# Scan, norms, order of the experts, cost table, and first passes held back while rows wait, in a decoder layer on eight cores

## The chip, the cores and the metric

The kernel runs on the 8 cores of one Trainium2 chip. The metric is the time of one execution in microseconds (us), set by the slowest core. A core has TensorE (PE in the profile, weight loads PEld), VectorE (DVE), ScalarE (ACT), GpSimd (POOL) and SyncE (SP, which issues DMAs). Each engine runs its own list of instructions in order, and they wait for each other through semaphores.

## The reference

One decoder layer, in float32, for x of 4 x 1024 x 256 and a context of 4 x 154 x 256. What is computed, shortened:

```python
def mamba(x):                                   # x = layernorm(x), then an rmsnorm inside
    x_in, z = split(rmsnorm(x) @ in_proj_w)     # 256 -> 2 x 512
    x_in = silu(x_in)
    a_mod = sigmoid(x_in @ A_proj_w + A_proj_b)
    B_in, C_in = x_in @ B_proj_w, x_in @ C_proj_w              # 16 states
    h[t] = a_mod[t] * a_base * h[t-1] + B_in[t] * x_in[t]      # over 1024 steps
    y[t] = h[t] . C_in[t]
    return residual + ((y + D * x_in) * silu(z)) @ out_proj_w
x = x + mamba(layernorm(x))
x = x + cross_attention(layernorm(x), context)   # 16 heads of 16, 154 keys
h = layernorm(x)                                 # the last block takes h in place of x
a = causal_attention(layernorm(h)) + h           # 16 heads of 16
h2 = layernorm(a)
w = softmax over the two largest of (h2 @ Wr + br)            # 8 experts
moe = sum_e w_e * (gelu(h2 @ e_w1[e] + e_b1[e]) @ e_w2[e] + e_b2[e])
x = x + moe + a
```

## The kernel before, in words

Two cores share one of the four batches. An even core has the role EARLIER (names begin with `early_`), an odd core LATER (`late_`). The early one scans three quarters of 256 tokens and owns 5 tiles of 128 tokens; the late one scans all four quarters and owns 3 tiles, the last ones, which attend to the most keys. Nothing passes between cores. The work runs in this order on each:

1. The scan, by quarter q (jobs named `m_...`). VectorE makes the norms' scales (`m_stats`, `m_norm1`, `m_norm2`, with a power on GpSimd between them). TensorE projects (`m_in`, `m_z`, `m_A`, `m_bc`). VectorE turns the decays into products over chunks of 8 tokens (`m_decay`: tiles F, F7, zx, kappa, P7) and folds z and D in (`m_fold`). The chunks' states are made for two of four channel groups at a time (p = 0, 1): `m_U` evicts TensorE's product into V, `m_scan` runs over the 32 chunks, `m_H` multiplies by kappa into J, `m_J` turns J on TensorE and ScalarE evicts it into JT, and `m_y` multiplies JT with C. VectorE multiplies the result into F and adds D * x_in * z. `m_out` is the output projection of a quarter.
2. Cross attention in units of four heads. A first pass makes the scores (L1579) and VectorE their maxima (L2291). The negated maxima (`neg`, L2310) are turned into rows by matmuls (`neg_rows`, L1595), which ScalarE evicts (L1885). A second pass makes the scores again with the row added (L1610), ScalarE takes exponentials (L1897), and `pv` multiplies with the values (L1632).
3. Causal self attention, in the same manner, after a join (`s_start`, `s_norm1`, `s_norm2`, ...) with two norms one inside the other.
4. The experts. A join makes h2 and the logits; `route` and `w_turn` the weights; then up steps (L1724), a gelu on ScalarE (L1937), its product with the tokens' shares on VectorE (`mid`, L2470 and L2472), and down steps (L1740), for 8 experts. Their weights arrive in pieces that ScalarE (L1926) and GpSimd (L2593) split into a high and a low part.

The order is not written by hand. When the program is built, the class `Plan` runs each stream of jobs as a generator against a clock for each engine, whose prices are the tables `WORK_US`, `PE_US` and `OUT_US`, and appends each job to `plan.items` when its turn comes. Streams have priorities (`STREAMS`: read, join, rows, end, first, second, mixture). TensorE's results go to six of the eight PSUM banks, which `fill` hands out. Every engine then emits the items of its own kinds in that order. So a price changes the program only by the order.

Before some jobs, TensorE runs filler matmuls of an identity (L1757), whose results nobody reads. Their number ahead of each job is in two tables, `EARLIER_FILLS` (241 matmuls) and `LATER_FILLS` (250):

```python
            for kind, *at in plan.items:
                if kind in does:
                    if (kind, *at) in share.fills:
                        fill_idle((kind, *at))
                    does[kind](*at)
```

## Time and profile before

| | |
|---|---|
| median of 3 runs | 636.63 us (634.04, 636.63, 637.83) |
| the profiled execution | 633.24 us, slowest core's span 629.3 us (core 4) |
| spans of the early cores 0, 2, 4, 6 | 627.9, 629.1, 629.3, 627.5 us; mean granted clock 0.965, 0.962, 0.957, 0.965 |
| spans of the late cores 1, 3, 5, 7 | 624.9, 619.8, 619.2, 622.9 us; clock 0.925, 0.938, 0.938, 0.935 |
| busy on core 4 | PE 566.3 us (90%), PEld 440.1, DVE 413.0 (66%), ACT 252.3 (40%), POOL 174.6 (28%) |

The profile is of one execution and shows its slowest core, 4. The span runs from a core's first instruction to its last; the execution's time is a little longer than the longest span. The clock is the share of full speed that TensorE was granted. TensorE's busy time holds the fillers too, 58.6 us in 220 recorded matmuls, so its 90% is not 90% of needed work.

### The profile page before, as it was taken

The page shows a single profiled execution, that of the slowest core. Times are in us where ns is not written, and L with a number is a line of the kernel's source. Part 1 is how long each engine was busy: PE and PEld are TensorE (multiplying, and loading weights), DVE is VectorE, ACT ScalarE, POOL GpSimd, SP SyncE. Part 2 cuts the span into 40 slices and gives each one's busy share as a digit, 9 for nine tenths or more (in the row PEclk, how much of TensorE's full clock was granted, in tenths as well). Part 3 has the DMA queues.
Part 4 walks back from the last instruction along what each step waited for, and adds up shares of the span by engine and source line. Part 5 has one row for each costly group of instructions (what it writes and reads, how often), then busy time and mean ns, then how long its engine had stood idle before and what let it go on. Part 6 is the DMA issues. An engine that isn't in the chain of part 4 may idle for free.

```text
span 629.3 us, 9793 instructions; the slowest of 8 cores (619.2 to 629.3 us)
## 1 busy us (share of the span) xinstructions
PE 566.3 (90%) x3759; PEld 440.1 (70%) x3780; DVE 413.0 (66%) x873; ACT 252.3 (40%) x491; POOL 174.6 (28%) x148
## 2 busy tenths in 40 slices
PE   7999799989777898878887978998999999999997
PEld 2768578556432454554543645997999999999996
DVE  5796888778560657683857651686666665657654
ACT  2432132002037364117351557455544444444751
POOL 1452031113160001200000001463643333344880
PEclk9999999989957889999898887999999999999999
DMA  7302000000440120442022101333432324242650
GB/s 237 78 15 51 1 1 1 1 0 20 122 147 19 26 51 27 123 114 69 17 76 57 58 29 34 97 114 112 133 116 55 119 56 135 69 89 72 216 174 21
DMA packets 42530, 46.45 MB, mean 74 GB/s; under 512 B 8729, under 2 KB 32620, under 8 KB 42476
## 3 DMA queue, kind: packets, MB, share of 16 engines
q1 hardware_dynamic: 42479, 45.78, 25.3%
q8 instruction: 31, 0.51, 0.3%
q14 instruction: 20, 0.16, 0.1%
HBM read 41.90 MB, written 3.86 MB: 73 GB/s over the span
## 4 chain that ended last, share of the span: by engine, by line
PE 59%; DVE 20%; ACT 5%; issue 3%; POOL 1%; DMA 0%; DVEq 0%; POOLq 0%
PE early_PS L1740 18%; PE early_PS L1724 17%; DVE early_mx L2291 4%; PE early_PS L1632 3%; PE early_PS L1610 3%; PE early_PS L1757 3%; DVE early_oT L2320 2%; PE early_PS L1316 2%; PE early_PS L1478 2%; ACT early_qs L1885 2%; PE early_PS L1579 1%; PE early_PS L1463 1%; PE early_PS L1643 1%; DVE early_V L2204 1%; DVE early_J L2216 1%
## 5 line engine op out<-in xcount | busy, mean ns | idle before, releaser
L2593 POOL TENSOR_TENSOR early_w<-early_w_in,early_w 128x512 fp32r<-128x512 f32 x96 | 123.2, 1293 | 173.3 <-ACT early_w L1926 172.9
L1740 PE MATMUL early_PS<-early_mid,early_w 128*128 128x384 f32 (+1 forms) x768 | 129.4, 311 | 1.4 <-DVE early_mid L2472 1.4
L1724 PE MATMUL early_PS<-early_h,early_w 128*128 128x384 f32 (+1 forms) x768 | 128.9, 310 | 0.6 <-DVE early_totals L2489 0.6
L1740 PEld LDWEIGHTS early_PS<-early_mid,early_w 128*128 128x128 f32 x768 | 116.0, 191 | 2.3 <-DVE early_mid L2472 1.7
L1724 PEld LDWEIGHTS early_PS<-early_h,early_w 128*128 128x128 f32 x768 | 115.8, 189 | 2.2 <-issue 1.2
L2470 DVE CAST early_mid<-early_PS 128x384 fp32r<-128x384 f32 (+1 forms) x96 | 57.7, 601 | 88.4 <-ACT early_PS L1937 88.3
L1937 ACT ACTIVATE early_PS<-early_PS,early_eb 128x384 f32<-128x384 f32 (+1 forms) x128 | 61.5, 500 | 113.0 <-PE early_PS L1724 112.7
L2291 DVE TENSOR_REDUCE early_mx<-early_PS 128x2 f32<-128x308 f32 (+5 forms) x104 | 55.2, 581 | 35.3 <-PE early_PS L1579 20.0
L1757 PE MATMUL early_PS<-early_ident_bf 128*128 128x512 bf16 x220 | 58.6, 410 | 18.8 <-DVE early_mx L2291 11.1
L1897 ACT ACTIVATE early_pt<-early_PS 77x384 f32<-77x384 f32 (+5 forms) x136 | 57.5, 490 | 42.4 <-PE early_PS L1610 22.4
L1926 ACT CAST early_w<-early_w_in 128x512 fp32r<-128x512 f32 x96 | 58.5, 616 | 13.2 <-DMA early_w_in<-in_L_ffn_e_w 12.7
L2472 DVE TENSOR_TENSOR early_mid<-early_PS,early_mid 128x384 fp32r<-128x384 f32 (+1 forms) x96 | 57.8, 602 | 3.3
L1757 PEld LDWEIGHTS early_PS<-early_ident_bf 128*128 128x128 bf16 x241 | 23.9, 103 | 44.8 <-DVE early_mx L2291 11.4
L2521 POOL TENSOR_TENSOR early_sc<-early_sc,early_half 128x3 f32<-128x3 f32 (+1 forms) x8 | 6.6, 830 | 155.2 <-DVE early_sc L2396 71.9
L1610 PE MATMUL early_PS<-early_qs,early_keys 99*128 99x256 bf16 (+4 forms) x192 | 42.3, 311 | 6.4 <-ACT early_qs L1885 4.0
L1610 PEld LDWEIGHTS early_PS<-early_qs,early_keys 99*128 99x128 bf16 (+1 forms) x192 | 19.5, 113 | 26.1 <-issue 8.1
L1579 PE MATMUL early_PS<-early_keys,early_qs 96*128 96x154 bf16 (+3 forms) x208 | 34.1, 275 | 4.0 <-DVE early_mx L2291 2.6
L1579 PEld LDWEIGHTS early_PS<-early_keys,early_qs 96*128 96x128 bf16 x208 | 18.7, 107 | 19.9 <-issue 8.3
L1885 ACT CAST early_qs<-early_PS 3x768 bf16<-3x768 f32 (+1 forms) x24 | 20.1, 862 | 30.4 <-PE early_PS L1595 30.3
L2557 POOL TENSOR_TENSOR early_W<-early_P,early_w_mamba 128x512 f32<-128x512 f32 x12 | 16.0, 1356 | 30.9 <-DVE early_V L2204 30.9
L2320 DVE RECIPROCAL early_oT<-early_PS 128x384 f32<-128x384 f32 (+1 forms) x8 | 17.3, 2157 | 10.6 <-PE early_PS L1643 10.6
L1632 PE MATMUL early_PS<-early_pt,early_va_or_context 128*17 128x256 f32 (+5 forms) x256 | 20.5, 397 | 3.7 <-ACT early_pt L1897 3.6
(256 smaller groups left out, 744.1 us busy)
## 6 DMA issues: line engine op xcount, KB each, us to landing
...
```

The source lines that it names most:

```text
L1579: m = nc.tensor.matmul(banks(use)[:, base + c0:base + c1], queries(s, n, slice(0, ROWS))[:, j, t * P:(t + 1) * P], keys(s, n, j, c0, c1)[0 ...
L1610: m = nc.tensor.matmul(banks(use)[0:ksz, base + a:base + w], keys(s, n, j, k0, k0 + ksz)[0:STACKED], queries(s, n, slice(0, STACKED))[:, j ...
L1724: m = nc.tensor.matmul(banks(use)[:, i * w:(i + 1) * w], w1[:, load % 2, k, a, f * P:(f + 1) * P], h2[:, k, bb, c0:c0 + w], start=(k == 0 ...
L1740: m = nc.tensor.matmul(banks(use)[:, k * stride:k * stride + w], w2[:, load % W2S, f, a, k * P:(k + 1) * P], mid[:, n % (LAG + 1), bb, i * ...
L1757: nc.tensor.matmul(PS[:, use.bank, :], ident_bf[:], ident_bf[:, 0:1].to_broadcast([P, BANK]), start=True, stop=True)
L1897: nc.scalar.activation(pt[0:ksz, index % PTS, j0 % 2:j0 % 2 + per, a:w], banks(use)[0:ksz, 0:per * w].rearrange("p (j k) -> p j k", j=per) ...
L1926: nc.scalar.copy(piece_to(load, i, 0), piece_from(load, i)).then_inc(hi_made, 1)
L1937: m = nc.scalar.activation(part, part, ACT.Gelu, bias=eb1[:, e, f:f + 1])
L2291: nc.vector.tensor_reduce(mx[:, unit(s, n) % 2, t, j0:j0 + per], src, AX.X, ALU.max).then_inc(evicted["dve"], 1)
L2470: middle.step(nc.vector.tensor_copy(hi, gelu))
L2472: nc.vector.tensor_tensor(lo, gelu, hi.bitcast(F32), ALU.subtract).then_inc(evicted["dve"], 1)
L2593: nc.gpsimd.tensor_tensor(piece_to(load, i, 1), piece_from(load, i), piece_to(load, i, 0).bitcast(F32), ALU.subtract).then_inc(lo_made, 1)
```

## The change

It has five parts.

*Scan.* J is no longer V times kappa. kappa is multiplied into the tile by which `m_U` evicts (F7 becomes K7, scaled by LIFT = 2^64), and into the carry. `m_H` becomes a copy on ScalarE. V and zx have two buffers. D * x_in * z is no longer made and added by VectorE: `m_y` adds one matmul with a diagonal matrix of D for each channel group.

```diff
+            def m_H(q, p):
+                I = group(q, p)
+                act.wait_ge(scanned, I + 1)
+                if I >= 1:
+                    wait_full("m_J", *group_at(I - 1))
+                nc.scalar.copy(J[:].rearrange("p h k (n c) -> p (k n) h c", n=N),
+                               V33[:, I % 2, :, 0:NC].rearrange("p s (h c) -> p s h c", c=CL)).then_inc(j_made, 1)
...
-                nc.vector.tensor_tensor(flat(P7[:, s]), flat(kappa[:, s]), f7, ALU.mult).then_inc(p7_made, 1)
+                own.step(nc.vector.scalar_tensor_tensor(K7[:, s, :, 0:NC - 1], F7[:, s, :, 0:NC - 1], LIFT,
+                                                        kappa[:, s, :, 1:NC], ALU.mult, ALU.mult))
+                nc.vector.tensor_scalar(K7[:, s, :, NC - 1], F7[:, s, :, NC - 1], LIFT, None, ALU.mult).then_inc(k7_made, 1)
...
-                if stage == 0:
-                    own.step(nc.vector.tensor_tensor(flat(F2[:, s]), flat(F2[:, s]), flat(z2[:, s]), ALU.mult))
-                    return
...
-                for c in range(KI):
-                    m = nc.vector.scalar_tensor_tensor(xin2[:, s, c, :], xin2[:, s, c, :], w_m["Dw"][:, c:c + 1],
-                                                       z2[:, s, c, :], ALU.mult, ALU.mult)
-                m.then_inc(folded, 1)
+                nc.vector.tensor_tensor(flat(F2[:, s]), flat(F2[:, s]), flat(z2[:, s]), ALU.mult).then_inc(folded, 1)
...
-                        m = nc.tensor.matmul(banks(use)[:, at:at + P], zT[:, t, d0:d0 + P],
-                                             Gm[:, t, :], start=False, stop=True, skip_group_check=True)
+                        nc.tensor.matmul(banks(use)[:, at:at + P], zT[:, t, d0:d0 + P],
+                                         Gm[:, t, :], start=False, stop=False, skip_group_check=True)
+                    m = nc.tensor.matmul(banks(use)[:, k * TQ:(k + 1) * TQ], diag_D[:, p * KP + k, :],
+                                         zx[:, q % 2, p * KP + k, :], start=False, stop=True, skip_group_check=True)
...
-                for k in range(KP):
-                    m = nc.vector.tensor_tensor(
-                        J[:, k].rearrange("p h (n c) -> p n h c", n=N),
-                        v.rearrange("p (k n) c -> p k n c", k=KP)[:, k, :, 0:NC].rearrange(
-                            "p n (h c) -> p n h c", c=CL),
-                        kappa[:, s, p * KP + k, :].rearrange("p (h c) -> p h c", c=CL).unsqueeze(1).to_broadcast(
-                            [P, N, TQ // HALF, CL]), ALU.mult)
-                m.then_inc(j_made, 1)
...
-                wait_evicted(dve, "m_y", q, p)
-                nc.vector.tensor_tensor(F, F, flat(xin2[:, q % 2, ks_, :]), ALU.add).then_inc(yz_made, 1)
```

*Norms.* The scales of two norms, one inside the other, come from one power on GpSimd. `m_norm1`, `m_norm2` become `m_norm`, and `s_norm1`, `s_norm2` become `s_norm`.

```diff
-            def second_norm(sc, moments):
-                own.step(nc.vector.tensor_tensor(sc[:, 3], sc[:, 0], sc[:, 0], ALU.mult))
-                own.settle()
-                own.step(nc.vector.tensor_tensor(sc[:, 3], sc[:, 3], moments[:, :, 1], ALU.mult))
-                own.settle()
+            def both_norms(sc, moments, eps, made):
+                own.step(nc.vector.tensor_scalar(sc[:, 3], moments[:, :, 1], 1.0 + eps, eps * 1e-5, ALU.mult, ALU.add))
+                nc.vector.tensor_scalar(sc[:, 2], moments[:, :, 1], 1e-5, None, ALU.add).then_inc(made, 1)
```

*Experts' order.* An up step may be planned once its h2 is made; only a job's share waits for the end of the mixture's join.

```diff
-                need = share.mixed(share.half_of_job(job)) + 1
-                yield 0.0, lambda: max(self.room(), 0.0 if self.done["mixture"] >= need else NEVER)
+                half = share.mixed(share.half_of_job(job))
+                yield 0.0, lambda: max(self.room(), self.h2_ready.get(half, NEVER))
                 if n == share.starts[job + 1] - 1:
+                    yield 0.0, self.after_done(("mixture", half + 1))
                     self.add("share", job)
```

*Table.* The prices are others (of `PE_US` two lines are shown), and both tables of fillers go. In their place the planner puts fillers where its own clock sees TensorE idle.

```diff
-PE_US = {"o_bias": 0.9, "m_turn": 0.32, "m_in": 6.12, "m_z": 1.7, "m_bc": 3.06, "m_A": 7.82, "m_rep": 1.26, "m_G": 0.4, "m_zT": 0.43,
+PE_US = {"o_bias": 0.9, "m_turn": 0.5, "m_in": 3.6, "m_z": 3.1, "m_bc": 1.45, "m_A": 5.9, "m_rep": 1.3, "m_G": 0.6, "m_zT": 1.0,
...
+    def stay_busy(self, start, free, *key):
+
+        idle = start - self.pe_end
+        if self.spare and idle >= IDLE:
+            self.items.insert(-1, ("busy", int((idle - SLACK) / FILL), None))
+        elif self.warm and free <= self.pe_end - SLACK and idle >= IDLE:
+            self.items.insert(-1, ("busy", int((idle - SLACK) / FILL), key))
```

IDLE is 0.9, SLACK 0.5, FILL 0.225. `warm` and `spare` are set behind the first quarter's m_A, and `spare` (fillers in a bank that the plan does not hand out) ends with the first `pv`. It comes to 167 fillers on an early core and 287 on a late one.

*First passes.* A group of a first pass takes no PSUM bank while a unit's maxima are made and its rows are not.

```diff
-            yield 0.0, lambda: self.room(size)
+            yield 0.0, lambda: NEVER if self.rows_due() else self.room(size)
...
+    def rows_due(self):
+
+        unit = self.share.order[self.done["rows"]] if self.done["rows"] < len(self.share.order) else None
+        return self.rows_ready.get(unit, NEVER) <= self.clock.at["pe"] + ROWS_AHEAD
```

What this does to the programs, at three places. First TensorE on an early core in quarter 1, from m_zT (the turning of zx) to J. Before:

```order
L1424 MATMUL early_PS<-early_ident,early_zx 128x128 x8
L1757 MATMUL early_PS<-early_ident_bf 128x512 x2
L1414 MATMUL early_PS<-early_bcs_BG_CG 128x128 x2
L1437 MATMUL early_PS<-early_BU,early_zT 128x16x16 x8
L1324 MATMUL early_PS<-early_xin_parts,early_w_A_parts 128x256 x48
L1449 MATMUL early_PS<-early_ident,early_J 128x128 x8
L1324 MATMUL early_PS<-early_xin_parts,early_w_bc_parts 32x256 x12
L1463 MATMUL early_PS<-early_CJ,early_JT 128x64 x2
L1467 MATMUL early_PS<-early_Gm,early_zT 128x128
```

After (lines have moved by 3 to 7):

```order
L1427 MATMUL early_PS<-early_ident,early_zx 128x128 x8
L1327 MATMUL early_PS<-early_xin_parts,early_w_A_parts 128x256 x48
L1417 MATMUL early_PS<-early_bcs_BG_CG 128x128 x2
L1440 MATMUL early_PS<-early_BU,early_zT 128x16x16 x8
L1327 MATMUL early_PS<-early_xin_parts,early_w_bc_parts 32x256 x12
L1763 MATMUL early_PS<-early_ident_bf 128x512 x12
L1452 MATMUL early_PS<-early_ident,early_J 128x128 x8
L1763 MATMUL early_PS<-early_ident_bf 128x512 x5
L1467 MATMUL early_PS<-early_CJ,early_JT 128x64 x2
```

m_A of the next quarter (L1324, now L1327) has moved ahead of m_G (L1414, now L1417) and m_U (L1437, now L1440), and fillers stand on both sides of the turning of J.

Second, TensorE on an early core at the start of cross attention: first passes (L1579, now L1586), fillers (L1757, now L1763), rows (L1595, now L1602), second passes (L1610, now L1617). Before:

```order
L1579 MATMUL early_PS<-early_keys,early_qs 128x154 x18
L1757 MATMUL early_PS<-early_ident_bf 128x512 x4
L1579 MATMUL early_PS<-early_keys,early_qs 128x154 x6
L1757 MATMUL early_PS<-early_ident_bf 128x512 x2
L1579 MATMUL early_PS<-early_keys,early_qs 128x154 x12
L1757 MATMUL early_PS<-early_ident_bf 128x512 x21
L1595 MATMUL early_PS<-early_ident_bf,early_neg 3x128 x12
L1757 MATMUL early_PS<-early_ident_bf 128x512 x2
L1595 MATMUL early_PS<-early_ident_bf,early_neg 3x128 x12
L1610 MATMUL early_PS<-early_qs,early_keys 77x384 x2
```

After:

```order
L1586 MATMUL early_PS<-early_keys,early_qs 128x154 x14
L1763 MATMUL early_PS<-early_ident_bf 128x512 x3
L1586 MATMUL early_PS<-early_keys,early_qs 128x154 x8
L1763 MATMUL early_PS<-early_ident_bf 128x512 x8
L1602 MATMUL early_PS<-early_ident_bf,early_neg 3x128 x12
L1586 MATMUL early_PS<-early_keys,early_qs 128x154 x8
L1617 MATMUL early_PS<-early_qs,early_keys 77x384
L1602 MATMUL early_PS<-early_ident_bf,early_neg 3x128 x6
L1617 MATMUL early_PS<-early_qs,early_keys 77x384 x4
L1602 MATMUL early_PS<-early_ident_bf,early_neg 3x128 x6
```

Before, three units' first passes and 27 fillers stand ahead of unit 0's rows; after, unit 0's 12 matmuls, ten of unit 1's 12 and 11 fillers do.

Third, TensorE on a late core at the join of the experts: logits (L1677 and L1678, now L1684 and L1685), w_turn (L1687, now L1694), e_bias (L1697, now L1704), up (L1724, now L1731), down (L1740, now L1747). Before:

```order
L1677 MATMUL late_PS<-late_Wr,late_xT 128x8 x2
L1678 MATMUL late_PS<-late_bcs_BG_CG 128x8
L1757 MATMUL late_PS<-late_ident_bf 128x512 x7
L1687 MATMUL late_PS<-late_ident,late_WT 8x128 x3
L1697 MATMUL late_PS<-late_bcs_BG_CG 128x256 x3
L1724 MATMUL late_PS<-late_h,late_w 128x384 x18
L1740 MATMUL late_PS<-late_mid,late_w 128x384 x6
```

After:

```order
L1684 MATMUL late_PS<-late_Wr,late_xT 128x8 x2
L1685 MATMUL late_PS<-late_bcs_BG_CG 128x8
L1731 MATMUL late_PS<-late_h,late_w 128x384 x18
L1747 MATMUL late_PS<-late_mid,late_w 128x384 x6
L1694 MATMUL late_PS<-late_ident,late_WT 8x128 x3
L1731 MATMUL late_PS<-late_h,late_w 128x384 x6
L1747 MATMUL late_PS<-late_mid,late_w 128x384 x6
L1704 MATMUL late_PS<-late_bcs_BG_CG 128x256 x3
```

Three up steps and one down now stand ahead of w_turn, and the fillers are gone from here.

## Rows read from the trace of the kernel before

One execution, times in us from the start of the core's span; the number after an x counts instructions.

**Rows 1.** Busy by stage, core 4: PE, PEld, DVE, ACT, POOL; PEclk, DMA, GB/s.
```profile
0.00:162.00 162.00, 145.29 (x799) 106.09 (x811) 124.82 (x278) 35.60 (x57) 40.73 (x38) 0.99 0.16 43
162.00:207.00 45.00, 34.07 (x181) 15.69 (x181) 18.36 (x47) 18.90 (x36) 12.34 (x11) 0.73 0.31 88
207.00:391.00 184.00, 154.46 (x1193) 90.53 (x1198) 118.21 (x271) 86.09 (x180) 10.48 (x13) 0.93 0.20 57
391.00:624.00 233.00, 230.85 (x1585) 227.16 (x1585) 149.42 (x275) 111.68 (x219) 111.09 (x87) 1.00 0.36 106
```

**Rows 2.** Of the fillers (L1757) alone: PE, PEld busy; PEclk, DMA, GB/s.
```profile
0.00:162.00 162.00, 27.45 (x116) 12.27 (x128) 0.99 0.16 43
162.00:207.00 45.00, 12.80 (x42) 4.48 (x41) 0.73 0.31 88
207.00:391.00 184.00, 17.27 (x60) 6.75 (x67) 0.93 0.20 57
```

**Rows 3.** Groups by line, core 4, scan stage: busy, mean ns | idle before.
```profile
L2216 DVE TENSOR_TENSOR early_J<-early_V,early_kappa 128x512 f32<-128x512 f32 x12 | 12.0, 1041 | 0.1
...
L2166 DVE SCALAR_TENSOR_TENSOR early_xin<-early_xin,early_w_mamba,early_z 128x256 f32<-128x256 f32 x12 | 6.5, 602 | 0.1
...
L2233 DVE TENSOR_TENSOR early_F<-early_F,early_xin 128x512 f32<-128x512 f32 x6 | 4.5, 757 | 0.2
...
L2110 DVE TENSOR_SCALAR early_decay<-early_decay 128x1024 f32<-128x1024 f32 x3 | 2.1, 688 | 0.0
...
L1851 ACT COPY early_JT<-early_PS 128x1024 f32<-128x1024 f32 x6 | 6.1, 1016 | 31.1 <-PE early_PS L1449 31.1
```

**Rows 4.** Timeline, core 4, VectorE: start, us, what, xcount [idle <-releaser].
```profile
70.07 1.29 DVE L2216 TENSOR_TENSOR early_J<-early_V,early_kappa 128x512 f32<-128x512 f32 x2
```

**Rows 5.** Timeline, core 4, TensorE, scan stage.
```profile
48.25 6.01 PE L1324 MATMUL early_PS<-early_xin_parts,early_w_A_parts 128*128 128x256 f32 x48
...
157.42 3.73 PE L1478 MATMUL early_PS<-early_w_mamba,early_F 128*128 128x256 f32 x16 [0.17 <-DVE early_F L2233]
```

**Rows 6.** Timeline, core 4, start of the program.
```profile
2.81 8.99 PE L1301 MATMUL early_PS<-early_half 128*8 128x512 f32 x14 [2.81 <-POOL early_half L2515]
...
25.43 1.57 ACT L1830 ACTIVATE early_decay<-early_PS,early_w_mamba 128x256 f32<-128x256 f32 x4 [4.33 <-PE early_PS L1316]
```

**Rows 7.** Timeline, core 4, start of cross attention.
```profile
174.77 0.18 DVE L2310 TENSOR_TENSOR early_neg<-early_mx_rest,early_neg 128x12 bf16<-128x12 f32 x1
...
180.27 0.62 ACT L1926 CAST early_w<-early_w_in 128x512 fp32r<-128x512 f32 x1 [0.78 <-DMA early_w_in<-in_L_ffn_e_w]
...
182.10 6.62 PE L1757 MATMUL early_PS<-early_ident_bf 128*128 128x512 bf16 x21 [3.77 <-DVE early_mx L2291]
...
189.18 1.49 ACT L1885 CAST early_qs<-early_PS 3x768 bf16<-3x768 f32 x2 [4.84 <-PE early_PS L1595]
...
191.33 0.52 PE L1610 MATMUL early_PS<-early_qs,early_keys 99*77 99x384 bf16 x2
```

**Rows 8.** Timeline, core 4, VectorE, a join of self attention.
```profile
263.47 0.16 DVE L2032 TENSOR_TENSOR early_sc<-early_sc 128x2 f32<-128x2 f32 x1 [2.70 <-POOL early_sc L2521]
...
265.04 0.73 DVE L2039 TENSOR_SCALAR early_tokens<-early_X,early_mv,early_sc 128x256 f32<-128x256 f32 x2
```

**Rows 9.** Timeline, core 1 (late), join of the experts.
```profile
475.26 2.01 PE L1757 MATMUL late_PS<-late_ident_bf 128*128 128x512 bf16 x7
...
476.60 1.28 ACT L1937 ACT_TABLE_LOAD   x1
...
479.58 2.92 PE L1697 MATMUL late_PS<-late_bcs_BG_CG 8*128 8x256 f32 x6 [0.64 <-DVE late_bcs_BG_CG L2453]
...
482.43 5.37 PE L1724 MATMUL late_PS<-late_h,late_w 128*128 128x384 f32 x18
...
487.64 1.21 PE L1740 MATMUL late_PS<-late_mid,late_w 128*128 128x384 f32 x6
...
488.69 1.20 PE L1724 MATMUL late_PS<-late_h,late_w 128*128 128x384 f32 x6
```

243 lines of the change are left out of this document (115 added, 128 removed).

## The prediction

> **What bounds the kernel now.** I read the spans of the eight cores first, then busy time by stage, then the filler matmuls in the same stages, and last the timelines of the places that the change touches. The profiled execution took 633.24 us; its slowest core spans 629.3 us, so 3.9 us lie around the span. The slowest core is an early one; the slowest late core spans 624.9 us. So the end is set by an early core as long as it gains less than 4 us more than the late ones.
>
> The early core in four stages is in [rows 1]. In the scan stage (0 to 162 us) VectorE is busy 124.8 of 162 us and TensorE 145.3, but 27.5 us of those are fillers [rows 2]. In 162 to 207 TensorE has 34.1 us of work, 12.8 of it fillers, at a granted clock of 0.73 of full speed: this stretch is the worst used of all. In 207 to 391 it stands idle 29.5 us and runs 17.3 us of fillers, clock 0.93. From 391 on TensorE is busy 230.9 of 233 us at clock 1.00: the experts' tail has a fixed length, and all gain must come from ahead of it.
>
> **The scan part (early core, 3 quarters).** The multiplication into J leaves VectorE (12.0 us in 12 instructions), the D fold goes (6.5 us), the addition to F goes (4.5 us) [rows 3]. That is 23.0 us of VectorE. Each quarter gets one small instruction more for K7, about 0.4 us going by the instructions on 128 x 128 nearby: 22 us net. This is the upper bound; it would need VectorE to be on the path all the time, and it is idle 37 of 162 us. On the path from one quarter's decay to its m_out I count:
> - J: the copy of 1024 elements on ScalarE takes 1.0 us by the nearest row, the eviction of the same size into JT [rows 3]. On VectorE a pair took 1.29 us at 70.07 [rows 4]. Six such pairs are 7.7 of the 12.0 us, so 4.3 us of slowing goes, and the rest is even: the 0.3 us gained by each copy pays the hop to another engine. -4.3.
> - The fold stands between zx and m_rep: -6.5.
> - The addition is on the path at the second y of a quarter: 3 x 0.75 = -2.2.
> - V is double, so the second m_U need not wait for J: one J a quarter, 3 x 1.29 = -3.9.
> - The product with diag_D: 12 matmuls of 256 columns. m_out has 8 of these, 16 rows, in 3.73 us [rows 5], so 0.47 us each: +5.6, all at the end of a y that VectorE waits for.
> - In quarter 1 the order now has m_A of the next quarter (48 rows, 6.01 us in [rows 5]) between m_zT and m_G. In quarter 0 it stood there already. +6.0.
>
> Sum -5.3; I take -5, so that the last m_out, at 157.4 now [rows 5], starts at about 152.5. Bounds: -22 (VectorE alone decides) and +8 (the matmuls and m_A cost in full 11.6 us, only the slowed J's are won back).
>
> One rule speaks against this step. The Trainium skill (ScalarE: Activation LUTs, Rules for kernel authors) puts mul and add on VectorE, not ScalarE, and gives an ACTIVATE on a [128, N] tile 186 ns + 0.833 N ns (What ACT_TABLE_LOAD costs), 1.04 us for our 1024. The copy's nearest row agrees with its figure, 1.02 us [rows 3]. An instruction on VectorE with one source of 1024 took 0.69 us [rows 3], so by the rule a copy there would be 0.35 us shorter on the path, 2 us over six; but it would hold VectorE 4.1 us more. I follow the rows: ScalarE is idle 126 of the 162 us.
>
> The edits at the head of the program cost and bring nothing: the first norm loses a round trip over GpSimd, about 1.5 us, but what it feeds stands behind TensorE's warming matmuls, which end only at 11.8 us [rows 6]; the making of diag_D (four activations, some 1.2 us) falls into an idle time of ScalarE of 4.33 us, ahead of 25.43 [rows 6]. If that cover were gone it would cost 1.2 us.
>
> **No first pass while rows wait.** The maxima of unit 0 are ready at 174.95, but the matmuls that turn them into rows run at 188.7, behind the first passes of units 1 and 2, 3.77 us of idling and 21 fillers (6.62 us) [rows 7]. Upper bound 10.4 us. In the new order 11 fillers and five of the six groups of unit 1 stand ahead. But ScalarE's queue holds five weight casts ahead of the eviction; the fifth started at 180.27 [rows 7], so two evictions (1.49 us for two) end near 182.4 and the second pass starts at about 184, against 191.33. -7 (from -10.4 to 0, if the passes postponed come back on the path).
>
> **Norms.** In the join of self attention the second half's waits cost from 263.47 to 265.04, a second GpSimd round trip and three small instructions [rows 8]. These 1.57 us go; the one pow is now twice as wide, 0.3 us. -1.3 (from -1.6 to 0). The other half's norm runs beside attention: 0.
>
> **Experts' order.** On the early core the order has seven up steps, not eight, ahead of the last output projection. A step of up or down lasts 1.04 us (from start to start in [rows 9]): at most 2 x 1.04 = +2.1 if attention were no shorter for it; I take +1. On the late core it is worth more. There the logits end at 475.26 and the first down starts at 487.64, 12.4 us, in which w_turn (half of its 1.7 us between the fillers and e_bias's wait), e_bias and three up steps need 0.8 + 1.6 + 3.1 = 5.5 us at full clock [rows 9]. The 6.9 us left go, less two table loads of 1.28 us [rows 9] since the route's exponential now stands between two gelus: -4.3.
>
> **The rest of attention.** New planner costs reorder 207 to 391 on the early core, where 46.8 us are idle or filler [rows 1, 2]. -8 (a sixth of it) to +6 (units out of step with their fetches); nothing here says which, so I take -1.
>
> **The sum.** Early core: -5 - 7 - 1.3 + 1 - 1 = -13.3, so 633.24 - 13.3 = 619.9 us. Late core: its four quarters bring 5 x 4/3 = 6.7, two norms 2.6, the order 4.3, with 1 for the rest 14.6 us: 624.9 + 3.9 - 14.6 = 614.2, below the early one. The median of the runs shown is 636.63, 3.4 us above the profiled execution; the same ratio (0.979) gives 623.2. Between the two I forecast 621 us.
>
> **Rivals.**
> 1. VectorE was the bound of the scan after all. For it: VectorE 77% busy with TensorE's work there padded by fillers. Against: it stands idle 37 us of that stage [rows 1], and diag_D lengthens TensorE's part, for which it then waits. Scan -18, the rest as above -8, rest of attention -4: 603 us.
> 2. The gain is eaten where it arises. The diagonal products and the early m_A take 11.6 us, and unit 0's second pass is followed by first passes that have only been moved, so scan 0, rows -2, norms -1: 630 to 636 us, no change; say 634.
> 3. Slower: TensorE's clock. Fillers that need no planned bank stop at the first product with the values; afterwards they come only where the planner's costs see 0.9 us of idling with a free bank. The clock was 0.73 in 162 to 207 [rows 1], where TensorE had waited 3.77 us at one place [rows 7] and then for maxima and exponentials; and 18 up rows took 5.37 us, when six take 1.04 behind them and 18 so 3.1 [rows 9]. If 207 to 391 fell from 0.93 to 0.73, its 137 us of real matmuls would take 137 x (0.93/0.73 - 1) = 37 us more. From half of it on the path, 18 us, it outweighs the rest: 638 to 645, say 641. For it: the late cores' mean clock is already 0.925 to 0.938, the early ones' 0.957 to 0.965. Against: the planner places about as many fillers as before there. The Trainium skill (TensorE: Matmul & The Clock Gate, HAM oscillation) has the same mechanism: idle gaps throttle the array, and the work after them runs at half speed. By that rule, the trace agrees (0.73), rival 3 is real wherever gaps stay open.
> 4. The change doesn't do what it says: some row units still wait behind first passes, because the rule looks at the planner's clock. Then -3 for -7: 625, inside my range.
>
> **How the numbers follow.** Forecast (gain of 8 to 20 us, rival 4 in it) 0.64; rival 1 0.15; rival 2 0.12; rival 3 0.06; 0.03 for gains between 3 and 8. The forecast's own range is 613 to 628. To hold 8 in 10 it reaches half into rivals 1 and 2: 606 to 633. A measurement of this kernel tells about 0.5% (3.2 us) from no change. Faster 0.64 + 0.15 + 0.03 + a little of rival 2 = 0.84; same 0.10; slower 0.06.
>
> **What would show it.** Right: m_out of the last quarter starts near 152.5 on an early core; J's copies on ScalarE near 1.0 us; y some 0.9 us longer; unit 0's second pass 12 to 13 us earlier than 191.3; one pow per self join; on the late core the first down within 7 us of the logits; the tail as long as before; an early core slowest. Wrong: a last m_out later than 156 or earlier than 145; a clock under 0.85 in 207 to 391; row units behind first passes; a late core slowest.

## Result: 639.75 us, slower by 0.55%

The changed kernel takes 639.75 us (median of 20 runs), the kernel before 636.94 in as many. The ratio is 1.0055, 95% interval 1.0033 to 1.0076: clear of the noise, and small. I had forecast 621 us and faster. The profiled execution took 639.77 us. The lines of its page on span, busy time and the chain that ended last (core 3):

```profile
span 638.4 us, 8496 instructions; the slowest of 8 cores (606.5 to 638.4 us)
...
PE 571.7 (90%) x3260; PEld 393.0 (62%) x3260; DVE 389.6 (61%) x768; ACT 247.3 (39%) x470; POOL 138.8 (22%) x113
...
PE 53%; DVE 19%; ACT 4%; issue 2%; DMA 1%; POOL 1%; DVEq 0%
```

The chain now names `late_` tiles: the slowest core is a late one. The spans and clocks of all eight:

```profile
core 0: 612.9 us, clock 0.947
core 1: 637.1 us, clock 0.933
core 2: 614.6 us, clock 0.947
core 3: 638.4 us, clock 0.930
core 4: 610.7 us, clock 0.950
core 5: 634.5 us, clock 0.935
core 6: 606.5 us, clock 0.963
core 7: 633.2 us, clock 0.943
```

The four early cores (even) span 606.5 to 614.6 us, where they had 627.5 to 629.3. The forecast for them was 616. The four late ones span 633.2 to 638.4, where they had 619.2 to 624.9; the forecast was 610. So the forecast for the early cores came true in size (by luck, as the terms below show), and the late ones went the other way by as much. In some executions the cores 0 to 3 or 4 to 7 show a lower clock and longer spans, whatever the kernel (where e9 to e12 ran, the cores 0 to 3), and the ratios and spans below leave these out.

Where it went, by stage. Each number is the median of four cores, in us, from the starts of matmuls in the timelines of one profiled execution (m_out marks a quarter's end; the 4th and the last `spread` mark the ends of cross and self attention):

| stage | early before | after | late before | after |
|---|---|---|---|---|
| start to first m_out | 78.4 | 76.8 | 86.5 | 88.5 |
| quarter 1 | 37.1 | 41.3 | 37.1 | 41.3 |
| quarter 2 | 41.2 | 32.3 | 47.5 | 44.0 |
| quarter 3 | | | 33.1 | 39.8 |
| last m_out to 4th spread | 91.7 | 92.2 | 103.3 | 113.0 |
| 4th to last spread | 148.0 | 134.8 | 147.3 | 146.2 |
| last spread to first down | (within) | (within) | 29.3 | 21.7 |
| to last down (early: from the last spread) | 226.2 | 228.6 | 130.6 | 134.8 |

The first row is not read as a result: it differs by up to 7 us between the cores of one run (early cores here: 74.8 to 81.5). The quarters behind it repeat to 0.1 us from core to core, with two exceptions (core 4 before, quarter 2: 42.3; core 1 after, quarter 3: 38.8), which makes single places readable.

**Quarter 1, both roles: +4.2.** TensorE on core 1, then VectorE:

```profile
104.18 1.09 PE L1427 MATMUL late_PS<-late_ident,late_zx 128*128 128x128 f32 x8
105.03 6.00 PE L1327 MATMUL late_PS<-late_xin_parts,late_w_A_parts 128*128 128x256 f32 x48
110.96 0.71 PE L1417 MATMUL late_PS<-late_bcs_BG_CG 16*128 16x128 f32 x4
```

```profile
105.78 0.41 DVE L2114 TENSOR_TENSOR late_bcs_BG_CG<-late_PS,late_gC 16x256 f32<-16x256 f32 x1
111.70 0.50 DVE L2187 COPY_PREDICATED late_Gm<-late_gmask,late_PS 128x128 f32<-128x128 int32 x2 [5.51 <-PE late_PS L1417]
```

m_A of the next quarter (L1327, 6.00 us) runs between m_zT and m_G. VectorE's part of what m_G and m_U need was there at 106.19, and ScalarE's (the eviction of zT, L1863) at 106.32. VectorE waits 5.51 us.

**Quarter 3 of the late cores: +6.7.** VectorE, GpSimd and TensorE on core 1:

```profile
181.93 1.23 DVE L2172 TENSOR_TENSOR late_zx<-late_zx,late_xin 128x1024 f32<-128x1024 f32 x1
183.08 0.83 DVE L1292 CAST late_parts<-late_full 128x512 bf16<-128x512 f32 x1
183.94 1.52 DVE L1294 TENSOR_TENSOR late_full<-late_full,late_parts 128x512 f32<-128x512 f32 x1
185.50 0.72 DVE L1296 CAST late_parts<-late_full 128x512 bf16<-128x512 f32 x1
186.25 1.52 DVE L1298 TENSOR_TENSOR late_parts<-late_full,late_parts 128x512 bf16<-128x512 f32 x1
187.70 2.07 DVE L2180 TENSOR_TENSOR late_F<-late_F,late_z 128x1024 f32<-128x1024 f32 x1
```

```profile
182.66 0.97 POOL L1292 CAST late_parts<-late_full 128x512 bf16<-128x512 f32 x1 [21.12 <-ACT late_full L1893]
...
187.19 3.48 POOL L2552 TENSOR_TENSOR late_W<-late_K,late_w_mamba 128x512 f32<-128x512 f32 x2
```

```profile
185.85 1.69 PE L1763 MATMUL late_PS<-late_ident_bf 128*128 128x512 bf16 x7
192.33 1.22 PE L1417 MATMUL late_PS<-late_bcs_BG_CG 16*128 16x128 f32 x4 [4.80 <-DVE late_bcs_BG_CG L2114]
193.47 5.43 PE L1440 MATMUL late_PS<-late_BU,late_zT 128*128 128x256 f32 x16
```

Before, VectorE went from zx straight to m_fold:

```profile
177.91 1.23 DVE L2150 TENSOR_TENSOR late_zx<-late_zx,late_xin 128x1024 f32<-128x1024 f32 x1
179.17 1.22 DVE L2159 TENSOR_TENSOR late_F<-late_F,late_z 128x1024 f32<-128x1024 f32 x1
```

Now the cross queries are split into bf16 parts (L1292 to L1298) ahead of m_fold (L2180) in VectorE's queue. TensorE, for which m_fold and m_rep come too late, idles 4.80 us ahead of m_G, and m_U then takes 5.43 us (3.72 in quarter 1 at clock 1.00): part of it runs at the lower of the clock's two levels. The granted clock of this quarter is 0.91 (1.00 before), and 0.68 from 193.4 to 199.0.

**Unit 0's rows, an early core (4):**

```profile
169.44 0.18 DVE L2310 TENSOR_TENSOR early_neg<-early_mx_rest,early_neg 128x12 bf16<-128x12 f32 x1
...
172.40 0.84 PE L1602 MATMUL early_PS<-early_ident_bf,early_neg 128*3 128x128 bf16 x12
...
175.00 0.62 ACT L1953 CAST early_w<-early_w_in 128x512 fp32r<-128x512 f32 x1 [0.29 <-DMA early_w_in<-in_L_ffn_e_w]
...
175.64 1.49 ACT L1912 CAST early_qs<-early_PS 3x768 bf16<-3x768 f32 x2
...
177.23 0.51 PE L1617 MATMUL early_PS<-early_qs,early_keys 99*77 99x384 bf16 x1
```

The matmuls into rows start 3.0 us behind the negated maxima (13.9 before, [rows 7]). Their eviction at 175.64 stands behind weight casts, as forecast. The second pass starts at 177.23; before it was 191.33.

**Joins.** VectorE on core 4, the same join as in [rows 8], then TensorE and ScalarE at the join of the experts on core 1, which answer to [rows 9]:

```profile
251.27 0.16 DVE L2062 TENSOR_SCALAR early_sc<-early_mv 128x2 f32<-128x2 f32 x1
252.56 0.73 DVE L2066 TENSOR_SCALAR early_tokens<-early_X,early_mv,early_sc 128x256 f32<-128x256 f32 x2 [1.13 <-POOL early_sc L2519]
```

```profile
490.75 4.86 PE L1731 MATMUL late_PS<-late_h,late_w 128*128 128x384 f32 x18
495.45 1.21 PE L1747 MATMUL late_PS<-late_mid,late_w 128*128 128x384 f32 x6
...
500.79 1.56 PE L1704 MATMUL late_PS<-late_bcs_BG_CG 8*128 8x256 f32 x6 [0.32 <-DVE late_bcs_BG_CG L2446]
```

```profile
494.18 1.28 ACT L1947 ACT_TABLE_LOAD   x1
...
496.06 1.28 ACT L1964 ACT_TABLE_LOAD   x1
```

In [rows 8] VectorE waited from 260.8 (263.47 less 2.70) and normalized at 265.04, 4.3 us later; now it waits 1.13 us. Of the 2.70 us only the last 0.7 was the power. GpSimd had come to it late, since pieces of a split and a memset stood ahead of it in its queue:

```profile
262.74 0.70 POOL L2521 TENSOR_TENSOR early_sc<-early_sc,early_half 128x2 f32<-128x2 f32 x1
```

In the changed kernel GpSimd was free there, and the wider power took it 1.01 us. On the late core the first down starts 4.7 us behind the logits (12.4 before), and the route's exponential costs two table loads of 1.28 us, between gelus.

### The profile page after: what moved, and what is told of

It reads as the page before. It is cut to its first block, busy times and chain, and to the rows that moved or that the text cites. A ratio compares the mean times of both kernels' runs of the same rounds, so it can differ in the third digit from the quotient of the medians.

```text
span 638.4 us, 8496 instructions; the slowest of 8 cores (606.5 to 638.4 us)
## 1 busy us (share of the span) xinstructions
PE 571.7 (90%) x3260; PEld 393.0 (62%) x3260; DVE 389.6 (61%) x768; ACT 247.3 (39%) x470; POOL 138.8 (22%) x113
## 4 chain that ended last, share of the span: by engine, by line
PE 53%; DVE 19%; ACT 4%; issue 2%; DMA 1%; POOL 1%; DVEq 0%
PE late_PS L1747 10%; PE late_PS L1731 10%; DVE late_mx L2291 6%; PE late_PS L1639 6%; PE late_PS L1617 3%; PE late_PS L1768 3%; PE late_PS L1586 3%; PE late_PS L1319 2%; PE late_PS L1650 2%; ACT late_pt L1924 2%; PE late_PS L1485 2%; PE late_PS L1602 2%; DVE late_oT L2320 1%; PE late_PS L1440 1%; DMA late_w_in<-in_L_ffn_e_w 1%
## 5 line engine op out<-in xcount | busy, mean ns | idle before, releaser
L2585 POOL TENSOR_TENSOR late_w<-late_w_in,late_w 128x512 fp32r<-128x512 f32 x64 | 82.2, 1287 | 95.6 <-ACT late_w L1953 95.6
L2291 DVE TENSOR_REDUCE late_mx<-late_PS 128x2 f32<-128x308 f32 (+3 forms) x112 | 75.6, 732 | 39.6 <-PE late_PS L1590 26.3
L1924 ACT ACTIVATE late_pt<-late_PS 128x384 f32<-128x384 f32 (+3 forms) x192 | 81.3, 520 | 45.7 <-PE late_PS L1617 31.6
L1731 PE MATMUL late_PS<-late_h,late_w 128*128 128x384 f32 x384 | 78.4, 340 | 0.0
L1747 PE MATMUL late_PS<-late_mid,late_w 128*128 128x384 f32 x384 | 77.1, 336 | 0.6 <-DVE late_mid L2465 0.5
L1731 PEld LDWEIGHTS late_PS<-late_h,late_w 128*128 128x128 f32 x384 | 68.8, 191 | 0.6 <-issue 0.6
L1747 PEld LDWEIGHTS late_PS<-late_mid,late_w 128*128 128x128 f32 x384 | 67.0, 188 | 1.7 <-DVE late_mid L2465 1.2
L1586 PE MATMUL late_PS<-late_keys,late_qs 96*128 96x154 bf16 (+1 forms) x224 | 47.9, 326 | 11.7 <-DVE late_mx L2291 7.2
L1617 PE MATMUL late_PS<-late_qs,late_keys 99*128 99x384 bf16 (+3 forms) x192 | 52.6, 362 | 6.3 <-ACT late_pt L1924 4.5
L2320 DVE RECIPROCAL late_oT<-late_PS 128x512 f32<-128x512 f32 (+1 forms) x6 | 18.5, 3090 | 47.7 <-PE late_PS L1650 47.7
L1617 PEld LDWEIGHTS late_PS<-late_qs,late_keys 99*128 99x128 bf16 (+1 forms) x192 | 18.8, 109 | 39.1 <-issue 13.8
L1586 PEld LDWEIGHTS late_PS<-late_keys,late_qs 96*128 96x128 bf16 x224 | 16.7, 104 | 36.8 <-DVE late_mx L2291 18.5
L1768 PE MATMUL late_PS<-late_ident_bf 128*128 128x512 bf16 x161 | 38.0, 383 | 0.0
L1763 PE MATMUL late_PS<-late_ident_bf 128*128 128x512 bf16 x126 | 30.9, 379 | 0.0
L2552 POOL TENSOR_TENSOR late_W<-late_K,late_w_mamba 128x512 f32<-128x512 f32 x16 | 19.4, 1232 | 46.6 <-DVE late_V L2220 46.6
```

The costliest lines, as they stand in the source:

```text
L1586: m = nc.tensor.matmul(banks(use)[:, base + c0:base + c1], queries(s, n, slice(0, ROWS))[:, j, t * P:(t + 1) * P], keys(s, n, j, c0, c1)[0 ...
L1617: m = nc.tensor.matmul(banks(use)[0:ksz, base + a:base + w], keys(s, n, j, k0, k0 + ksz)[0:STACKED], queries(s, n, slice(0, STACKED))[:, j ...
L1731: m = nc.tensor.matmul(banks(use)[:, i * w:(i + 1) * w], w1[:, load % 2, k, a, f * P:(f + 1) * P], h2[:, k, bb, c0:c0 + w], start=(k == 0 ...
L1747: m = nc.tensor.matmul(banks(use)[:, k * stride:k * stride + w], w2[:, load % W2S, f, a, k * P:(k + 1) * P], mid[:, n % (LAG + 1), bb, i * ...
L1768: nc.tensor.matmul(PS[:, uses[key].bank, :], ident_bf[:], ident_bf[:, 0:1].to_broadcast([P, BANK]), start=True, stop=True)
L1924: nc.scalar.activation(pt[0:ksz, index % PTS, j0 % 2:j0 % 2 + per, a:w], banks(use)[0:ksz, 0:per * w].rearrange("p (j k) -> p j k", j=per) ...
```

## The experiments

Ratios are against the kernel before, run beside each experiment. My theory after the result: the new instructions gain on both roles, and the order that the planner now makes costs the late cores. The rivals: the instructions themselves, the hold on first passes, the fillers.

### The planner's inputs, one taken back at a time

```diff
 e1: WORK_US, PE_US, OUT_US of the kernel before
 e2:
-            yield 0.0, lambda: NEVER if self.rows_due() else self.room(size)
+            yield 0.0, lambda: self.room(size)
 e3:
+        return
         idle = start - self.pe_end
```

> The changed kernel with the prices of the table before (the planner still sets the fillers). My theory, that the late cores lost by the order which the new prices give: with the old ones m_A of the next quarter goes back behind m_U in quarter 1 and the split's work on VectorE no longer stands ahead of m_fold in the last quarter, so a late core's last m_out starts near 205 us (215.4 changed) and its span falls from 637 to about 626 us. Rival, that the scan's new instructions themselves or the held-back first passes cost it: the late cores stay at 634 to 638 us. The early cores: 612 to 622 us by either.

Measured: 651.66 us, late cores 646.4 to 648.5. My expectation fell. Quarter 1 is 37.1 again, but quarter 2 takes 55.2 us on the late cores and 53.5 on the early ones. With the old prices the new planner takes m_rep for late and puts 53 fillers ahead of it on the late cores, 72 on the early ones. (On core 4 another 5.70 us of quarter 2 is a wait for the queries' transfer, as a first pass stands ahead of m_out.) The prices can't be judged apart from the planner that reads them.

> The changed kernel without the rule that holds first passes back while rows wait. Theory that the hold costs the late cores 7 us within cross attention (from the first second pass to the fourth spread it took 98 us, 99 before; but from the first spread to the fourth 74 us, 66 before): late spans fall by 3 to 7 us, early ones rise by up to 7, because the second pass of unit 0 comes later. Rival, that the hold is a gain on both: both roles rise by 3 to 7 us.

Measured: 650.31 us, ratio 1.0226 (1.0177 to 1.0275); early spans 624.2 to 631.0, late 639.2 to 648.9. My expectation fell: the hold is a gain on both roles, some 18 us early and 12 late, and more than the 3 to 7 of the rival. From the last m_out to the 4th spread a late core takes 125.4 us without it and 113.0 with it, an early one 99.0 and 92.2.

> The changed kernel without any planned filler. Rival theory that the fillers are in the way of needed matmuls (31 of them, 7.6 us, in a late core's second quarter): the late cores' scan ends 10 or more us sooner and the time falls. My theory, that they stand where TensorE waits anyway and only 0.7 us a quarter of them is in the way, and that the clock pays for their absence: in the scan no more than 3 us are won, and from the join on the granted clock falls below 0.90 in stretches that had more; the time is the same or up to 15 us longer.

Measured: 654.60 us, ratio 1.0293 (1.0232 to 1.0355). Late quarters of 43.0, 46.5, 38.2 us, where 32, 28 and 36 fillers had stood in the changed kernel (41.3, 44.0, 39.8), so fillers are not what costs in quarters 1 and 2; quarter 3 is 1.6 us shorter without. Early quarter 2 takes 36.9 instead of 32.3, at a granted clock of 0.77 on core 2 (1.00 on core 4 of the changed kernel). On the late cores the mean granted clock falls from 0.930 to 0.943 down to 0.870 to 0.882. My theory holds for clock and time; no part of the scan but quarter 3 was won.

### Is it the order, or the instructions?

e4 gives the late cores the whole program of before. e5 puts the new instructions of scan and norms under the planner of before, with its prices and hand tables of fillers:

```diff
 e4:
-        decoder_layer(nc, io, out, LATER)
+        decoder_layer_before(nc, io, out, LATER_BEFORE)
 e5, the items of the planner of before:
+            if kind in ("m_norm1", "s_norm1") or (kind == "m_fold" and item[2] == 1):
+                continue
+            items.append(({"m_norm2": "m_norm", "s_norm2": "s_norm"}.get(kind, kind),) + ...)
```

> The changed program on the early (even) cores, the program before on the late (odd) ones. If the roles are independent, the early cores span 607 to 615 us as in the changed kernel and the late ones 619 to 625 as before; the time is then 625 + 4 = 629 us, ratio to before 0.988, and this beats both kernels. Rival: the roles slow each other through what they share (memory, the throttle of the clock), and the late cores come out over 630 us.

Measured: 630.09 us, early 608.3 to 615.5, late 618.3 to 627.9. The roles are independent to within 2 or 3 us (late median 625.8, 623.6 in the kernel before beside it).

> The new instructions of scan and norms, in the order, with the fillers, the prices, the experts' rule and without the hold of the kernel before (planner of before; only the items that no longer exist are dropped, m_H goes to ScalarE). My theory, that the new instructions gain on both roles and the new order takes it back on the late ones: a late core's quarters 1, 2, 3 take at most the 37.1, 47.5, 33.1 us of before and in sum 3 to 10 us less, both roles' spans fall by 3 to 10 us: 615 to 622 late, 620 to 626 early, time 624 to 631. Rival, that the new instructions themselves lengthen the late cores' scan (diagonal products, the hop to ScalarE): late 626 or more.

Measured: 630.83 us, ratio 0.9910 (0.9881 to 0.9938). In the profiled execution early cores span 624.8 to 626.5, late ones 611.7 to 616.6; over all its runs the medians are 625.1 and 617.2 (630.6 and 622.0 in the kernel before beside it). So the instructions gain 5 us on either role, a part of what I had forecast, and all that the late cores lost (14 us against before, some 19 against this kernel) is order, in which I count fillers, hold and the experts' rule. The quarters: 38.2, 46.6, 31.3 late (37.1, 47.5, 33.1 before), 38.2 and 38.9 early (37.1, 41.2). In one and the same order the scan code is worth 1 to 2 us in these quarters, less than the 3 to 10 that I expected, and quarter 1 is 1.1 us longer with it: of the 4.2 us that quarter 1 lost in the changed kernel, 1.1 are the instructions'.

### Which places of the order

```diff
 e6, and e7 with it:
+        yield 0.0, lambda: 0.0 if q < 2 or ("m_U", q - 1, KI // KP - 1) in self.uses else NEVER
         done = yield from self.through("act", "m_A", q, after=self.channels[q])
 e7:
+        yield 0.0, lambda: 0.0 if self.done["prepared"] >= self.share.quarters else NEVER
         yield from self.split(CROSS, 1, h)
 e8, which leaves out the term D * x_in * z:
-                    m = nc.tensor.matmul(banks(use)[:, k * TQ:(k + 1) * TQ], diag_D[:, p * KP + k, :],
-                                         zx[:, q % 2, p * KP + k, :], start=False, stop=True, skip_group_check=True)
```

> The changed kernel, but m_A of the next quarter may be planned only behind m_U of this one, in the second quarter and later. Theory: quarter 1 falls from 41.3 to 37 us on both roles, on the late one also quarter 2 by up to 4 us; late spans 628 to 634. Rival, that the quarter is bound by TensorE's work (40.7 of 41.3 us busy): it stays at 41.

Measured: 634.71 us, ratio 0.9982 (0.9964 to 1.0001). Quarter 1 is 38.2 on both roles (41.3), quarter 2 of the late ones 39.9 (44.0): m_A ahead of m_G costs 3.1 and 4.1 us. Late spans 630.9 to 632.8.

> As the run before, and the split of the cross queries waits until the last quarter's m_fold is planned. Theory: a late core's last quarter falls from 39.8 to 34 us, since VectorE's 4.7 us of splitting no longer stands ahead of m_fold and m_rep; late spans another 3 to 6 us shorter, 623 to 630. Rival: the split is needed for the first scores, so the second pass of unit 0 comes no sooner than 229 us and nothing is won.

Measured: 628.76 us, ratio 0.9884 (0.9853 to 0.9914). Late quarter 3 is 31.8 (38.9 in e6), but from the last m_out to the 4th spread it takes 117.2 (112.5): of 7.1 us won, 4.7 come back. Both expectations hold in part. VectorE on core 1, m_fold and then the split:

```profile
174.84 1.23 DVE L2182 TENSOR_TENSOR late_F<-late_F,late_z 128x1024 f32<-128x1024 f32 x1
...
189.34 0.43 DVE L1294 CAST late_parts<-late_full 128x512 bf16<-128x512 f32 x1
189.80 0.69 DVE L1296 TENSOR_TENSOR late_full<-late_full,late_parts 128x512 f32<-128x512 f32 x1
190.53 0.43 DVE L1298 CAST late_parts<-late_full 128x512 bf16<-128x512 f32 x1
190.99 0.69 DVE L1300 TENSOR_TENSOR late_parts<-late_full,late_parts 128x512 bf16<-128x512 f32 x1
```

> The changed kernel without the four products a quarter with diag_D: the term D x z is left out. I priced a product at 0.47 us, 0.94 us a y, 1.9 us a quarter. If each is on the path, the late scan ends 7 to 8 us sooner and the early one 5 to 6; if TensorE waits there for ScalarE and VectorE anyway, less than 3 us.

Measured: 640.17 us. Late quarters 40.4, 43.2, 37.3: 0.9, 0.8 and 2.5 us shorter than changed; early ones 0.8 and 1.7 shorter. The products cost 4 us of a late core's scan and 2.5 of an early one's, and the time does not tell it.

### The other parts, on top of the new instructions in the old order

The spans of e9 to e12 are of the cores 4 to 7. There the kernel before has medians of 629.8 us early and 623.2 late.

```diff
 e10: e5 with rows_due() and its condition    e11: e5 with the up steps' condition on h2_ready
 e12, the changed kernel:
-                nc.scalar.copy(J[:].rearrange("p h k (n c) -> p (k n) h c", n=N),
+                nc.vector.tensor_copy(J[:].rearrange("p h k (n c) -> p (k n) h c", n=N),
```

> New instructions, order and fillers of before, but with the rule that holds first passes back. From the run with new prices, where taking the rule away cost the early cores 17 us and the late ones 11: by the theory that the rule itself is worth it, the early cores fall from 625 to 610 to 618 us. On the late cores its order changes little at unit 0, so they stay within 4 us of 614. Rival, that the rule only mends what the new prices broke: the early cores stay at 622 to 627.

Measured in the profiled execution: early 628.4 and 625.0, late 610.1 and 615.7; medians of all runs 625.0 and 612.9. From the last m_out to the 4th spread an early core takes 93.3 us (91.7 in e5), a late one 100.2 (99.5). The hold wins nothing there in the old order. The rival holds on the early cores. The late median is 4 us under that of e5, from another chip, and no stage of the two profiled executions shows where.

> New instructions, order and fillers of before, but up steps may be planned once h2 is made. I priced the rule at -4.3 us on the late cores and +1 on the early ones; with the changed kernel the late cores took 21.7 us from the last spread to the first down (29.2 before) and 134.9 from there to the end (130.6 before), so in sum 3.2 us less. Expected: late 608 to 612 us, early 624 to 627.

Measured: early 621.8 and 615.7, late 616.9 and 618.1 (in e10 610.1 and 615.7); medians over the runs 615.9 and 616.6. From the last spread to the first down a late core takes 22.4 us (28.5 in e10) but 134.8 to the last down (131.1); cross attention came out 6 us longer too, as the planner also starts other things at other times. Expected was a gain on the late cores; it came on the early ones, where it takes 365 us from the 4th spread to the last down (373 in e10).

> The changed kernel with m_H's copy on VectorE. A rule of the Trainium skill (ScalarE: Activation LUTs, Rules for kernel authors) keeps plain arithmetic off ScalarE. By the rows the copy takes 1.04 us on ScalarE; if VectorE takes 0.7 us and is idle there (15 of 41 us in a late quarter), each of 8 copies saves 0.3 us and a hop, 2 to 4 us in sum on the late cores. If its place in VectorE's queue, behind decay steps, delays it, the scan is longer by 1 to 4 us.

Measured: 650.01 us, 642.03 in the kernel before on this chip, ratio 1.0130 (1.0022 to 1.0239). Quarters 1 and 2 are 42.5 and 45.2 on the late cores, 1.2 us longer each. Two of the copies on VectorE, core 1:

```profile
160.54 1.55 DVE L2223 COPY late_J<-late_V 128x1024 f32<-128x1024 f32 x1
...
170.44 0.69 DVE L2223 COPY late_J<-late_V 128x1024 f32<-128x1024 f32 x1
```

The first copy takes 1.55 us beside GpSimd's making of W (L2551, 160.49 to 163.00), the second 0.69, with GpSimd idle. The Trainium skill (SBUF — State Buffer, Who interferes with whom) says that VectorE, in a two-port mode or with two inputs in SBUF, and GpSimd contend for one pair of ports, and that whichever issues first holds it for the whole instruction; the two durations agree. The slow copy falls at the first group of a quarter, and VectorE comes to m_U of the second group later. That this makes the 1.2 us is argued: the move also changed the planner's order, and no run parts the two.

### What makes the late order bad, and what the hold is worth

```diff
 e14: e5 with the new prices    e15: e14 with rows_due() and its condition
 e17: the changed kernel, stay_busy off, and the hand tables of before
```

> New instructions, fillers of before by the hand table, no hold, experts' rule of before, but the new prices. Theory, that the price table alone makes the late cores' loss, since it alone puts m_A ahead of m_G in quarter 1, the split behind the last m_y of quarter 2 and all first passes of units 1 and 2 ahead of unit 0's rows: late cores rise from 614 to 632 to 645 us. Rival, that it took the planned fillers or the other rules: late cores stay below 625. Early cores: 620 to 632, as with new prices and no hold (629).

Measured: 660.52 us, ratio 1.0375 (1.0340 to 1.0409), late 652.4 to 656.8, early 650.0 to 655.1. The price table alone, without hold and planned fillers, costs 37 us on the late cores and 27 on the early ones (medians of the runs' spans, against e5's), more than I expected on both. TensorE on core 1, first passes (L1599), rows (L1615), second pass (L1630):

```profile
220.09 1.25 PE L1599 MATMUL late_PS<-late_keys,late_qs 96*128 96x154 bf16 x12
...
225.51 2.36 PE L1599 MATMUL late_PS<-late_keys,late_qs 96*128 96x154 bf16 x12 [1.34 <-DVE late_mx L2304]
...
234.68 1.87 PE L1615 MATMUL late_PS<-late_ident_bf,late_neg 128*3 128x128 bf16 x16
...
240.20 0.41 PE L1630 MATMUL late_PS<-late_qs,late_keys 99*77 99x512 bf16 x1
```

Quarter 3 took 38.9 us (31.3 in e5), from the last m_out to the 4th spread 127.3 (99.5), and the start up to the first m_out 91.3 (85.1). The first passes of three units come ahead of unit 0's rows.

> As the run before with the hold. The hold alone won nothing in the order of before (early 626, 625 without). Theory, that it mends what the new prices do to the rows: against the run before the early cores fall by 8 to 17 us and the late ones by 6 to 12. Rival: it wins under 4 us on both, and the 17 us that were lost without it in the changed kernel came from the planned fillers.

Measured: 642.60 us, ratio 1.0093 (1.0063 to 1.0123); early 627.2 to 630.2, late 634.3 to 641.9. The hold gives back 24 us of it on the early cores and 16 on the late ones. Both are more than I expected. The hold is a repair of what the new prices do to unit 0's rows, and wins nothing on the early cores in an order that hasn't that fault (e10).

> The changed kernel with the hand tables of fillers of before in place of the planned ones. The early cores' last quarter took 32.3 us with planned fillers and 37.6 to 38.9 us in the kernels with new instructions and the hand tables (29, 17 and 14 fillers at three places there). Theory, that those three numbers were right for the old instructions and now stand on the path: 37 to 39 us, early spans 611 to 620. Rival, that it is the order of the jobs: 32 to 34 us. Late cores: quarters as changed within 1.5 us, spans 634 to 645.

Measured: 641.51 us, ratio 1.0071 (1.0045 to 1.0097), early 622.7 to 625.0 (I expected 611 to 620), late 634.2 to 639.1. The early cores' quarter 2 takes 37.8 us, quarter 1 43.2 (41.3 changed). The fillers in that quarter on core 4, of e17 and of the changed kernel (columns as in [rows 2]):

```profile
122.10:159.90 37.80, 14.31 (x62) 6.27 (x65) 1.00 0.00 0
```

```profile
116.14:148.46 32.32, 9.79 (x42) 4.29 (x44) 1.00 0.00 1
```

At full clock in both, 20 fillers fewer and 5.5 us shorter. Of the early cores' gain in quarter 2 (41.2 to 32.3) the new instructions make 2.3 us (e5), the planned fillers in place of the old ones 5.5. With none at all it was 36.9 us at a lower clock (e3), so both too many and none cost; whether the old ones cost by their number or their places was not parted.

### Each role in its better order

> New instructions on all cores; the early cores in the changed order with m_A of the next quarter behind m_U, the late cores in the order and with the fillers of the kernel before. Theory, that the change's loss is in the late cores' order alone: early cores span 603 to 611 us, late ones 612 to 617, time 616 + 4 = 620, ratio to before 0.975. Rival: a faster role slows the other through the memory or the clock's throttle, and the late cores come out over 620 us.

Measured: 629.55 us over six runs (642.03 before). In the profiled execution early 606.7 and 613.2, late 608.4 and 611.8; but the medians of all runs are 608.3 early, as expected, and 620.0 late, above the expected 612 to 617 and at the edge of the rival. e16 is the same kernel on another chip.

> New instructions on all cores. Early cores: changed order, m_A of the next quarter behind m_U. Late cores: order and fillers of before, but m_A behind m_U in their third quarter too, where the kernel before had it in front. Theory from the run that moved m_A in the changed order (quarter 2 on the late cores fell from 44.0 to 39.9 us): the late cores' quarter 2 falls from 46.6 to 42 to 44 us and their spans to 609 to 615; the early ones span 603 to 611. Time 614 to 620, ratio 0.967 to 0.977. Rival, that split and o_bias in that quarter decide it: late 612 to 618 as without it.

Measured: 640.40 us, ratio 1.0039 (1.0012 to 1.0067), late median 635.4. The late cores' quarter 2 stayed at 47.7, and quarter 3 rose to 43.0 (31.3): with m_A behind m_U the planner put the split behind the last m_y, and on VectorE zx and m_fold of the next quarter behind the split (179.53 to 184.57). TensorE, core 1:

```profile
186.91 1.97 PE L4048 MATMUL late_PS<-late_ident,late_zx 128*128 128x128 f32 x8 [5.68 <-DVE late_zx L4793]
```

Behind it 14 fillers take 4.95 us at clock 0.64, and VectorE waits 3.99 us for what follows them. So this is the fault of the changed kernel's quarter 3 made anew, in the old order: 12 us of one quarter. Both expectations fell, the rival's too, which had the late cores at 612 to 618. Cross attention takes 106.8 us, 7 more than in e5, which is not explained.

> The kernel of e9 once more, since one die of that chip was disturbed: new instructions on all cores, changed order with m_A behind m_U on the early ones, order and fillers of before on the late ones. From the medians of e6 for the early cores (607 us) and e5 for the late ones (617 us): the slowest of eight near 621 us, time 622 to 628, ratio to before 0.98 to 0.985. Rival, that what a late core does depends on the faster early ones: late spans over 624 us and a ratio over 0.985.

Measured: 625.26 us (before 637.27), ratio 0.9834 (0.9799 to 0.9869), as expected. It beats both kernels. Early cores span 602.4 to 615.6, late ones 612.7 to 621.4 in the profiled execution; the late median of all runs is 620.2, 3 us above that of e5, so a small effect of one role on the other isn't excluded.

## Why the prediction was wrong

The step that failed is the late core's sum: "its four quarters bring 5 x 4/3 = 6.7", "with 1 for the rest". I had worked out the early core's scan place by place and scaled it. In the order of the late core stood the split ahead of m_fold, which I had not looked for. Its three quarters behind the first took 7.4 us more, where four were to take 6.7 less. The term "1 for the rest" stands where cross attention took 9.7 us more; the sum has no term for what the new order does to the late core's first passes and rows. Both come of the order that the new prices make (e5, e6, e7, e14), not of the new instructions. Start to end, a late core took 14 us more instead of 14.6 less. So a late core ends the program, which I had listed among the signs of being wrong, and in no rival.

Point by point:
- *Early core, sum.* Forecast -13.3 of 633.2; the medians of the stages give -17 (623.1 to 606.5, last down). The size is luck: cross attention brought nothing for the 7 forecast, and the term that I took at -1 brought 13.2.
- *Scan, early.* Forecast -5. Quarters 1 and 2 together 78.3 to 73.6, -4.7, and the last m_out on core 4 starts at 148.5, not 152.5. J's copy took 1.04 us for 1.0. A product with diag_D was priced at 0.47 us. It is two of the recorded rows, which take 0.60 us by themselves (2.4 for the eight of a quarter) and 0.44 from their start to that of the next matmul, so the price was right; but of the 3.8 us for two quarters only 2.5 are on the path (e8). m_A ahead of m_G was priced at +6.0 and costs 3.1 (e6). I had not priced the fillers: 5.5 us of the gain in quarter 2 is theirs (e17), not the instructions' (2.3). Rows of the two on core 1, quarter 1:

```profile
L1473 PE MATMUL late_PS<-late_zx,late_diag_D 128*128 128x256 f32 x8 | 2.4, 380 | 0.0
...
L1870 ACT COPY late_J<-late_V 128x1024 f32<-128x1024 f32 x2 | 2.1, 1045 | 8.1 <-DVE late_V L2220 8.1
```

- *Rows.* Forecast -7 at the second pass, "from -10.4 to 0, if the passes postponed come back". Unit 0's second pass came 14.1 us earlier on core 4, 9 of them from the start and the scan, so 5.2 by the hold. But from last m_out to the 4th spread it is 91.7 before, 92.2 after: the postponed passes came back, as I had bounded. As one term in itself the hold is worth 7 us there (e2), against the new prices' loss.
- *Norms.* Forecast -1.3 a join in self attention; at the one shown 3.1 us went (4.3 to 1.1), since GpSimd was no longer busy when the power was asked for. That part is order, and not a term of my sum. The wider power takes 0.31 us more than the old one (0.70 to 1.01), as priced.
- *Experts' order.* Late core: forecast -4.3; -7.6 to the first down and +4.2 behind it, -3.4. Early core: forecast +1; +2.4.
- *Rest of attention, early.* Forecast -1 within -8 to +6; it was -13.2 in self attention and beyond that range. With new prices and no hold it is -4.1 (e2), with old order and new instructions -0.8 (e5), with prices and hold -13.2 again (e15). In the new prices' order it needs the hold. It isn't the only way there: in the old order the rule on up steps alone gave 8 us up to the last down (e11).
- *Rivals.* None had it. Rival 3, the clock, does not: the mean clock of late cores is 0.930 to 0.943 (0.925 to 0.938 before). Rival 2 names the early m_A and the postponed passes, but as gains eaten where they arise, 634 us; on a late core the three quarters and cross attention took 17 us more (7.4 and 9.7), and the split it doesn't name.

What stays open: why a late core's cross attention takes 113.0 us and not 99.5, in detail. The prices cause it, and the hold takes back 16.5 of the 27.8 us that they cost in the old order (e14, e15); which of the changed starts decides was not tried. Of the 9.7 us against the kernel before, 7.8 lie between the first and the fourth spread (66.3 before, 74.1 after), 1.9 ahead of the first. From the first to the second, core 1 took 19.7 us at clock 1.00 before and 24.9 at 0.86 after, so a part of it is clock; how much was not parted.
